# First shared pair started among the last weighted sums, the late low parts moved to GpSimd, the last routing cut in pieces

## The diff under test

- The first shared pair's `rows_back(0)`, `split_rows(0)`, `low_rows(0)` and `up(0)` move into the last items of the attention's list; the PSUM banks are put in another order so that psX and psH lie where the exponentials' banks were. `rows_back(1)` follows that list.
- The low parts of the last seven weight units go from VectorE to GpSimd, after the late items there and ahead of its eight scatters; the slots of their high parts on ScalarE go from i = 0, 1, 3, 4 to i = 1, 2, 3, 4.
- The last routing runs in eight pieces rather than four, over 15 slots rather than 11; its `rank` goes from slot (3, first) to (3, second), its `list` from (4, first) to (5, first).
- The scatters of the third quarter that lay behind the start of the last head group's sixth step go behind the late `cp` items on GpSimd.
- The loads of the first three late weight units wait for the last scores rather than the last weighted sum; each early shared pair waits for the scatters of its own quarter alone.

```diff
-    steps += [[("gate", b, q)], [("route", b, q)], [("rank", b, q)], [("list", 1)]]
+    steps += [[("gate", b, q)], [("route", b, q)], [("hits", b, q)], [("shares", b, q)], [("rank", b, q)],
+              [("counts", 1)], [("tiles", 1)], [("list", 1)]]
...
+def scatters_last(seq):
+
+    first = seq.index(("st", NK - 1, 5, 0))
+    late = [item for item in seq[first:] if item[0] == "scat"]
+    return [item for n, item in enumerate(seq) if n < first or item[0] != "scat"], late
...
-SLOTS = dict(zip([(i, second) for i in range(-2, 3) for second in range(2)][:9] + [(3, 0), (4, 0)], STEPS_LATE))
+SLOTS = dict(zip([(i, second) for i in range(-2, 6) for second in range(2)], STEPS_LATE))
...
-LAST_AT = {0: LASTU[0:2], 1: LASTU[2:4], 3: LASTU[4:6], 4: LASTU[6:]}
+LAST_AT = {1: LASTU[0:2], 2: LASTU[2:4], 3: LASTU[4:6], 4: LASTU[6:]}
...
+            sp.wait_ge(s_T, T_NO[LAST_ST])
+            for u in LASTU[0:3]:
+                load_weights(u)
             sp.wait_ge(s_pv, len(PV_NO))
-            for u in LASTU[0:4]:
-                load_weights(u)
+            load_weights(LASTU[3])
...
+            left = list(SCAT_LATE)
             for item in LATE:
                 run(item)
+                if item[0] == "cp" and left:
+                    run(left.pop(0))
+            for item in left:
+                run(item)
+            for n, u in enumerate(LASTU):
+                hi, lo, raw = weight_part(u)
+                pool.wait_ge(s_whi2, n + 1)
+                nc.gpsimd.tensor_tensor(lo, raw, hi.bitcast(F32), ALU.subtract).then_inc(s_wlo2, 1)
...
+            for item in SEQ:
+                if item == LAST_EVAC:
+                    act.wait_ge(s_pv, last_pv(0))
+                    split_rows(0)
+                run(item)
...
-                for u in LAST_AT.get(i, ()):
-                    hi, lo, raw = weight_part(u)
-                    dve.wait_ge(s_whi2, LASTU.index(u) + 1)
-                    nc.vector.tensor_tensor(lo, raw, hi.bitcast(F32), ALU.subtract).then_inc(s_wlo2, 1)
...
-                    if n == 0 or n >= EARLY:
-                        for h in range(GROUPS - 1 if n == 0 else GROUPS):
-                            dve.wait_ge(s_scat[h], 16 * TH * TOPK)
+                    dve.wait_ge(s_scat[2 * n // TH], 16 * TH * TOPK)
...
+                if item == LAST_NORM:
+                    dve.wait_ge(s_pv, last_pv(1))
+                    low_rows(0)
...
+            for item in SEQ:
+                if item == LAST_PV:
+                    pe.wait_ge(s_Tfree, BEFORE_LATE["T"])
+                    rows_back(0)
+                if item == LAST_NORM:
+                    up(0)
+                run(item)
+            rows_back(1)
```

More of the change, by code:

```diff
@@ L454, in rows_steps @@
                       if 0 <= s - lag < TH])
-    steps += [[("gate", b, q)], [("route", b, q)], [("rank", b, q)], [("list", 1)]]
-    return steps
-SEQ = plan()
+    steps += [[("gate", b, q)], [("route", b, q)], [("hits", b, q)], [("shares", b, q)], [("rank", b, q)],
+              [("counts", 1)], [("tiles", 1)], [("list", 1)]]
+    return steps
+def scatters_last(seq):
+    first = seq.index(("st", NK - 1, 5, 0))
+    late = [item for item in seq[first:] if item[0] == "scat"]
+    return [item for n, item in enumerate(seq) if n < first or item[0] != "scat"], late
+SEQ, SCAT_LATE = scatters_last(plan())
+LAST_PV, LAST_EVAC, LAST_NORM = [[i for i in SEQ if i[0] == kind][-1] for kind in ("pv", "evac", "norm")]
+LAST_ST = [i for i in SEQ if i[0] == "st"][-1]
 STEPS_LATE = rows_steps()
 LATE = [item for step in STEPS_LATE for item in step]
-SLOTS = dict(zip([(i, second) for i in range(-2, 3) for second in range(2)][:9] + [(3, 0), (4, 0)], STEPS_LATE))
+SLOTS = dict(zip([(i, second) for i in range(-2, 6) for second in range(2)], STEPS_LATE))
 def late(i, second):
@@ L479, with last_pv @@
 PV_NO, EVAC_NO = count("pv"), count("evac")
+def last_pv(slot):
+    return max(n for n in PV_NO.values() if (n - 1) % NPROB == slot)
 PROJ_NO, CP_NO, LN_NO = count("proj"), count("cp"), count("ln")
@@ L653, in attention_moe @@
         psR = pb("psR", [P, HALF], F32, moe)
+        psR2 = pb("psR2", [P, HALF], F32, moe)
+        psY = pb("psY", [P, 2, HALF], F32, moe)
         psX = pb("psX", [P, 2, KC, P], F32, moe)
@@ L656, in attention_moe @@
         psG = pb("psG", [P, 2, 2, P], F32, moe)
-        psR2 = pb("psR2", [P, HALF], F32, moe)
-        psY = pb("psY", [P, 2, HALF], F32, moe)
         moe.close()
@@ L1198, in run @@
                         nc.scalar.copy(hi, raw).then_inc(s_whi, 1)
-            for item in SEQ:
-                run(item)
             def split_rows(m):
@@ L1255, in _ @@
                     scaled(i - 2)
-                if i + 2 < NPAIR:
+                if 0 < i + 2 < NPAIR:
                     split_rows(i + 2)
@@ L1301, in _, with route_hits, route_shares @@
             link(nc.vector.tensor_scalar(gb_b[:, :], gb_b[:, :], 0.5, None, ALU.add))
+            def route_hits(tiles):
+                idf = x1row[:, tiles, ID]
+                link(nc.vector.tensor_tensor(
+                    hit[:, :, :, :], iota_b[:, :].unsqueeze(1).unsqueeze(1).to_broadcast([P, TH, TOPK, NE]),
+                    idf.unsqueeze(3).to_broadcast([P, TH, TOPK, NE]), ALU.is_equal))
+                with nc.allow_low_precision("0 or 1 and their sums below 2, exact in bf16"):
+                    nc.vector.tensor_reduce(out=pick[:, :, :], in_=hit[:, :, :, :].rearrange("p i k e -> p i e k"),
+                                            op=ALU.add, axis=AX_X).then_inc(s_pick, 1)
+            def route_shares(tiles):
+                link(nc.vector.tensor_reduce(out=tsum[:, :, 0], in_=top[:, :, 0:TOPK], op=ALU.add, axis=AX_X))
+                link(nc.vector.reciprocal(trec[:, :, :], tsum[:, :, :]))
+                nc.vector.scalar_tensor_tensor(out=x1row[:, tiles, WT], in0=top[:, :, 0:TOPK], scalar=0.5,
+                                               in1=trec[:, :, :].to_broadcast([P, TH, TOPK]), op0=ALU.mult, op1=ALU.mult)
             def run(item):
@@ L1403, in run @@
                     link(last)
[L1404 to L1416, removed]
+                    link(nc.vector.tensor_copy(x1row[:, tiles, ID], idx[:, :, 0:TOPK]))
+                    if item not in LATE:
+                        route_hits(tiles)
+                        route_shares(tiles)
+                elif kind in ("hits", "shares"):
+                    _, b, q = item
+                    t0 = tile_of(b, q * TH)
+                    (route_hits if kind == "hits" else route_shares)(slice(t0, t0 + TH))
+                elif kind == "counts":
+                    tile_counts(True)
+                elif kind == "tiles":
+                    tile_rows(True)
                 elif kind == "rank":
@@ L1428, in run @@
                     nc.vector.tensor_copy(slotu[:, h, :, :], slots[:, :, :]).then_inc(s_slot, 1)
-                    if item[1] == B - 1:
-                        tile_list(item)
+                    if item[1] == B - 1 and item not in LATE:
+                        dve.wait_ge(s_Sfree, S_NO[item])
+                        tile_counts(False)
+                        tile_rows(False)
                 elif kind == "list":
@@ L1443, in run, with tile_counts @@
                                             ALU.subtract).then_inc(s_wlob, 1)
-            def tile_list(item):
-                rest_of = item in LATE
-                dve.wait_ge(s_Sfree, S_NO[item])
+            def tile_counts(rest_of):
                 if rest_of:
+                    dve.wait_ge(s_Sfree, S_NO[("rank", B - 1, NHALF - 1)])
                     nc.vector.tensor_copy(BI[:, :], base[0:1, :]).then_inc(s_bi, 1)
@@ L1460, in tile_list, with tile_rows @@
                 link(nc.vector.tensor_tensor_scan(nt[:, 1, :], one16[:, :], nt[:, 0, :], 0.0, ALU.mult, ALU.add))
+            def tile_rows(rest_of):
                 link(nc.vector.tensor_scalar(nt[:, 2, :], nt[:, 1, :], jcol[:, 0:1], None, ALU.is_le))
@@ L1783, in run @@
                     last.then_inc(s_S, 1)
[L1785 to L1790, removed]
             experts = {}
@@ L1867, in down @@
                 last.then_inc(s_down, 1)
+            for item in SEQ:
+                if item == LAST_PV:
[3 more added lines that the diff above has]
+                    up(0)
+                run(item)
+            rows_back(1)
+            pe.wait_ge(s_Sfree, BEFORE_LATE["S"])
+            pe.wait_ge(s_evac, NK)
             for i in range(-2, NPAIR + 1):
-                if i + 2 < NPAIR:
+                if 1 < i + 2 < NPAIR:
                     rows_back(i + 2)
-                if 0 <= i + 1 < NPAIR:
+                if 0 < i + 1 < NPAIR:
                     up(i + 1)
```

## What the kernel has to compute

```python
# x: (2, 1024, 256); 16 query heads of 16, 4 key/value heads; 16 experts, the best 4 of a token
x = layernorm(x + attention(x))                      # causal, with a rotation by head number
scores = sigmoid(x @ gate_w.T) + gate_b
weights, indices = top_k(scores, 4)
weights = weights / weights.sum(-1)
shared = silu(x @ w1s) * (x @ w3s) @ w2s
# for every token and each of its 4 experts e, weighted by weights:
routed = silu((x @ w1[e]) * (x @ w3[e])) @ w2[e]
x = layernorm(x + shared + routed)
```

## The kernel as it stood

| | before |
|---|---|
| median of the runs | 638.4 us |
| the profiled execution's own time | 635.28 us |
| its span | 633.5 us |
| PE (TensorE) busy | 558.7 us, 88% |
| DVE (VectorE) busy | 452.4 us, 71% |
| ACT (ScalarE) busy | 344.0 us, 54% |
| POOL (GpSimd) busy | 299.7 us, 47% |
| PE busy in 350 to 370 us, the end of attention | 11.98 of 20 us, granted clock 0.71 and 0.67 |
| PE busy in 370 to 410 us, the shared pairs | 31.36 of 40 us |
| DVE busy in 390 to 410 us | 19.10 of 20 us |
| PE busy in 420 to 440 us, the first routed pairs | 19.97 of 20 us |

### One profiled run, no edit

The page is one execution under the profiler, slowest core; times in us unless marked ns, Lnnn a source line. Parts: engine busy times, 40 slices in busy tenths (PEclk is TensorE's granted clock), DMA queues, the critical chain, the costliest instruction groups (busy, mean ns, idle before and its releaser), DMA issues.

```text
span 633.5 us, 12293 instructions
## 1 busy us (share of the span) xinstructions
PE 558.7 (88%) x3790; PEld 369.0 (58%) x3790; DVE 452.4 (71%) x1143; ACT 344.0 (54%) x759; POOL 299.7 (47%) x461
## 2 busy tenths in 40 slices
PE   3879999999789999998998688699879999999771
PEld 3534553463324544344442167599879999999650
DVE  5175877988578889998884057977657777776583
ACT  2216666776448776754678436345545655555222
POOL 3103355531831234557636630437777777777231
PEclk9879999999889999989999779899999999999996
DMA  4552491410811244112101134255444433441393
GB/s 129 81 111 51 103 245 44 81 39 2 189 37 45 54 68 69 53 47 80 62 24 49 69 115 121 69 150 166 142 139 125 147 116 102 123 123 68 146 403 115
DMA packets 53742, 64.96 MB, mean 103 GB/s; under 512 B 8123, under 2 KB 47438, under 8 KB 53680
## 3 DMA queue, kind: packets, MB, share of 16 engines
q1 hardware_dynamic: 46160, 46.45, 28.9%
q0 software_dynamic: 7104, 17.60, 8.0%
q10 hardware_dynamic: 416, 0.13, 0.1%
HBM read 32.49 MB, written 25.76 MB: 92 GB/s over the span
## 4 chain that ended last, share of the span: by engine, by line
PE 56%; DVE 13%; issue 10%; POOL 10%; DMA 4%; ACT 4%; SPq 1%; another core or an unknown queue 1%; POOLq 0%; ACTq 0%; DVEq 0%
PE psS L1664 9%; PE psO L1649 9%; PE psT L1634 9%; PE psH L1839 8%; DVE MX L1334 4%; PE psS L1725 4%; POOL y_scratch L1074 4%; POOL xs_scratch L996 3%; PE psS L1669 2%; ACT prob L1113 2%; PE psX L1807 2%; PE psG L1850 2%; PE psS L1735 1%; POOL prs L1066 1%; PE psS L1749 1%
## 5 line engine op out<-in xcount | busy, mean ns | idle before, releaser
L1113 ACT ACTIVATE prob<-psT 128x512 f32<-128x512 f32 (+3 forms) x384 | 162.8, 496 | 72.9 <-PE psT L1634 61.6
L1334 DVE TENSOR_REDUCE MX<-psS 128x1 f32<-128x512 f32 (+3 forms) x344 | 182.7, 595 | 20.4 <-PE psS L1664 6.3
L1634 PE MATMUL psT<-QS,KS 98*128 98x512 bf16 (+3 forms) x384 | 109.9, 340 | 11.1 <-ACT prob L1113 5.9
L1664 PE MATMUL psS<-KS,QS 96*128 96x512 bf16 (+3 forms) x384 | 108.2, 339 | 4.0 <-DVE MX L1334 1.8
L1074 POOL DMA_INDIRECT y_scratch<-ys,dst x80 | 81.2, 1015 | 37.0 <-POOL dst L1067 18.7
L1025 POOL TENSOR_SCALAR_AFFINE_SELECT prob<-prob 128x512 f32<-128x512 f32 x64 | 40.7, 639 | 103.6 <-ACT prob L1113 101.4
L1649 PE MATMUL psO<-prob,V 128*32 128x512 f32 (+3 forms) x768 | 84.7, 517 | 2.1 <-POOL prob L1025 1.6
L1839 PE MATMUL psH<-wU,xh 128*128 (+1 forms) x384 | 81.8, 335 | 0.9 <-issue 0.8
L996 POOL DMA_INDIRECT xs_scratch<-x1row,slotu x64 | 64.1, 1001 | 36.9 <-DVE slotu L1428 19.7
L1634 PEld LDWEIGHTS psT<-QS,KS 98*128 98x128 bf16 x384 | 34.5, 99 | 71.1 <-ACT prob L1113 44.5
L1664 PEld LDWEIGHTS psS<-KS,QS 96*128 96x128 bf16 x384 | 36.3, 100 | 56.0 <-DVE MX L1334 30.2
(11 more groups left out here) (250 smaller groups left out, 1001.9 us busy)
## 6 DMA issues: line engine op xcount, KB each, us to landing
xs<-xs_scratch SPq DMA_DIRECT2D x80, 134.0 KB
y<-y_scratch SPq DMA_DIRECT2D x16, 512.0 KB, 10.7
QS<-qp SPq DMA_DIRECT2D x48, 128.0 KB, 4.6
wU_raw<-in_L_ffn_w_routed_dram SPq DMA_DIRECT2D x32, 176.0 KB, 3.3
xs_scratch<-padrow SPq DMA_DIRECT2D x1, 2144.0 KB
xs_scratch<-padrow SPq DMA_DIRECT2D x16, 134.0 KB
x1row<-in_L_attn_x_dram SPq DMA_DIRECT2D x4, 512.0 KB, 6.3
out_dram<-x1row SPq DMA_DIRECT2D x8, 256.0 KB, 4.3
```

The costliest lines, as they stand in the source:

```text
L1113: nc.scalar.activation(prob[:, step % NPROB, h, 0:HALF - c0], ps[:, 0:HALF - c0], ACT.Exp).then_inc(s_Tfree, 1)
L1334: nc.vector.tensor_reduce(out=MX[:, c0 // HALF, heads[0]:heads[-1] + 1, i - TH * q], in_=src, op=ALU.max, axis=AX_X).then_inc(s_Sfree, 1)
L1634: mm(ps[:, 0:HALF - c0], KS[b][:, g, j * P:(j + 1) * P], QS[:, QAT[(k // 2) % NSLOT], g % 2 * G + h, c0:HALF], start=True, stop=True).then ...
L1664: last = mm(ps[:, e * dist:e * dist + cols], QS[0:ROWS, QAT[(k // 2) % NSLOT], g % 2 * G + h, (i - TH * q) * P:(i - TH * q + 1) * P], KS[b ...
```

## Forecast, written ahead of the run

Shared pairs wait for VectorE; from the first send GpSimd (POOL) sets the pace. Most of the 11 us gain is lost on POOL: 638.4 - 5 = 633.4, taken as 633.8 for scatter delays between layernorm powers; range 629.5 to 639.0 us.

## On the chip

New time over old: 1.0062, so slower.

The changed kernel takes 642.08 us (median; 638.51 to 649.79) where the kernel before takes 638.34: the ratio is 1.0062, with a 95% interval of 1.0040 to 1.0084. It is slower by 0.6%, about 4 us. The longest run, 649.79 us, had a granted clock of 0.932, the lowest of all, and isn't in the ratio.

The account below looks back on a forecast made before the run.

Parts of the forecast that it names:

- a shift of 5 us to the earlier: From GpSimd's first send on: the send comes near 421 instead of 426.18, and this phase merely shifts by 5 us.
- 6 us off VectorE: Where shared pairs give way to routed ones: seven low parts of about 0.85 us leave VectorE.
- the shared pairs shorten by 11 us: Shared pairs, said to wait for VectorE, shorten so that the first routed pair starts near 401.5 instead of 413.00.
- the end of the last one at 401.5 us: On GpSimd: low parts of 1.70 us each, the last following ScalarE's iteration 4 split; eight scatters start only about 1 us earlier.
- 13 us of idle time on GpSimd: Ahead of GpSimd's first send at 426.18: idle 13 us that shrink, bringing the send near 421.
- the low parts took 1.7 us each on GpSimd: Late weights' low parts on GpSimd: 1.70 us each.
- GpSimd set the pace: From the first send on, GpSimd bounds the kernel at 5.29 us from one scatter to the next until all eight are out.
- the early first pair brought little: At attention's end: one pair's rows and products done there bring little at once, since the output rows then wait behind them.
- The way to a slower kernel that the forecast named: Latency-bound late rows do not shorten; last low part near 409, scatters with chooses end near 422, about 641 us; slower: 0.14.

## Review

### Why the prediction was wrong

The forecast was 633.8 us, 4.6 us faster, from a sum whose main term is a shift of 5 us to the earlier of everything from GpSimd's first send on; the kernel became 3.7 us slower, and in the traces that send came 7.2 us later. The main cause is the move of the seven low parts of the late weights from VectorE to GpSimd: with them alone put back on VectorE the changed kernel took 635.93 us, and the kernel before with that move alone took 646.54 us; the kernel before took 639.26 us beside them, so that is 0.41% less and 1.2% more. It costs in two ways.

First, VectorE was not relieved. The forecast took 6 us off VectorE and let the shared pairs shorten by 11 us, with the first routed pair at 401.5 us. This step failed: it started at 411.13. The seven low parts of 0.85 us had left VectorE, but while GpSimd worked on them, some of VectorE's other instructions took up to 1.5 us longer. The timeline of after, POOL's low parts (x2 is two merged) and VectorE's instructions beside them:

```profile
388.01 3.52 POOL L1081 TENSOR_TENSOR wU<-wU_raw,wU 128x704 fp32r<-128x704 f32 x2 [2.49 <-ACT wU L1302]
...
389.89 1.93 DVE L1555 SCALAR_TENSOR_TENSOR w<-t,z 128x96 f32<-128x96 f32 x2
...
394.30 3.34 POOL L1081 TENSOR_TENSOR wU<-wU_raw,wU 128x704 fp32r<-128x704 f32 x2 [2.76 <-ACT wU L1302]
...
394.83 1.20 DVE L1452 CAST x1row<-idx 128x16 f32<-128x16 uint32 x1
...
396.07 0.69 DVE L1562 TENSOR_TENSOR gl<-psG,gh 128x512 fp32r<-128x512 f32 x1
...
396.68 1.24 DVE L1336 TENSOR_TENSOR hit<-iota_b,x1row 128x256 f32<-128x256 f32 x1
```

The same instructions before, when GpSimd was idle:

```profile
392.22 0.42 DVE L1508 SCALAR_TENSOR_TENSOR w<-t,z 128x96 f32<-128x96 f32 x2
...
395.65 0.17 DVE L1405 CAST x1row<-idx 128x16 f32<-128x16 uint32 x1
...
395.86 0.42 DVE L1406 TENSOR_TENSOR hit<-iota_b,x1row 128x256 f32<-128x256 f32 x1
...
397.33 0.68 DVE L1515 TENSOR_TENSOR gl<-psG,gh 128x512 fp32r<-128x512 f32 x1
```

A cast of 128x16 takes 1.20 us instead of 0.17, the compare that writes `hit` 1.24 instead of 0.42. Over seven such rows (0.72, 1.93, 1.20, 1.24, 0.59, 1.12, 1.30 us, against 0.42, 0.42, 0.17, 0.42, 0.41, 0.18, 0.17) VectorE lost 5.9 us, as much as the low parts had cost it (5.95 us); 3.9 us of it fell on the five rows with two inputs in SBUF, 2.0 us on the two casts. The subtraction that writes `gl` takes 0.69 us against 0.68: one of its inputs lies in PSUM. The Trainium skill, page "SBUF — State Buffer", section "Who interferes with whom", says that a VectorE instruction with two SBUF inputs contends with a GpSimd instruction that reads SBUF, not with one that only writes it, and calls the port pair that the two engines share an exclusive lock. The trace agrees: with the low parts replaced by fills of the same tile, which read nothing, the compare took 0.41 us. The cast has one input and waited too, 1.20 us beside a low part and 0.59 beside a fill.

How much of the 11 us there was to have, the run with these fills shows (ScalarE's splits one iteration earlier as well): the first routed pair started at 401.46 us, 26.4 us after the second shared pair's products, against 35.4 before, 33.4 in the changed kernel and 31.1 with the earlier splits alone. So a relief of nearly that size, 9 us, was reached only with the low parts' reads gone and the last split earlier. Even there the first send came 48.6 us after the second pair's products, as before, with a stop of ScalarE of 6.64 us, whose releaser the profile doesn't name, in its chain of waits; the kernel took 634.71 us against 635.98 for the kernel before (ratio 0.9979, 0.9949 to 1.0009). That an earlier first routed pair brings the first send forward is thus not shown by any run.

Second, GpSimd's own order. The forecast did see that the eight scatters stand behind the low parts, and put the end of the last one at 401.5 us, so that the scatters would start 1 us earlier. This step failed too: it ended at 410.05, behind ScalarE's last split, which started at 407.54: the pairs had hardly shortened, so iteration 4 came no earlier. The scatters started at 410.21 instead of 402.53, the first send at 433.34 instead of 426.18 (the forecast had 421). With ScalarE's splits, and so the low parts, one iteration earlier, the scatters started at 406.61 and the kernel took 639.57 us, even with before (ratio 1.0007, 0.9975 to 1.0039). Measured from the second pair's products, the scatters started after 32.4 us in the changed kernel, after 28.8 with the earlier splits and after 24.0 with fills as well; before it was 24.9. By these traces, one of each, 3.6 us are the place in the queue and 4.8 us the hold-up of VectorE; a part of the 4.8 may come from the fills' being shorter (9.8 us in all against 11.7).

The forecast also read 13 us of idle time on GpSimd ahead of its first send. That is the whole stretch from 412.83 to 426.18; four `choose` run in it, and the idle stretches between them add up to 9.0 us (1.70, 2.38, 2.91 and 1.98).

What held: the low parts took 1.7 us each on GpSimd; from the first send on GpSimd set the pace, 5.26 us from one scatter to the next, so that a delay at its start went through to the last scatter, 7.2 us at either; and the early first pair brought little: the ratio to before is 1.0062 with it and 1.0058 (1.0023 to 1.0094) without. The way to a slower kernel that the forecast named (low parts ending near 409 us, 641 us in all) is nearly what happened; it had been given a chance of 0.14, and its reason was not the latency of the late rows but the two engines in each other's way and the place of the last low part.

Left open: the changed kernel with the low parts put back is 3.3 us faster than before, yet counted from the second pair's products its last scatter comes 1.9 us later (90.3 us against 88.5). In its trace these products start at 374.43 us against 377.62, but that can be the draw of one trace: the changed kernel runs the same instructions up to there and started them at 377.77. The first shared pair's products ran at a clock that gave 0.88 us for four in the one trace and 1.41 us in the other, and the granted clock from 350 to 370 us was 0.91 against 0.74. Which part of the change gives the 3.3 us is not shown.

### What to carry to other kernels

To relieve VectorE by GpSimd, look at what both read: here VectorE's instructions with two inputs in SBUF took up to 3.23 us rather than 0.42 while GpSimd's subtractions read SBUF, and 5.9 us came back where 6.0 had been moved. And look at what stands behind the moved work in GpSimd's order; here it was the scatters, on which the pace of the next 60 us (410 to 473) hung. An early end that a forecast gives to moved work must not rest on the very relief that the move is to bring.

### What the runs showed beside that

ScalarE stood still during the scatters of the last quarter for a reason that the profile doesn't name. In after, ScalarE and VectorE both go on at 421.8 us, about 1.4 us after the eighth scatter ended (420.39):

```profile
421.75 0.76 DVE L1583 SCALAR_TENSOR_TENSOR x1row<-psY,x1row 128x256 f32<-128x256 f32 x2 [4.76 <-remote]
...
421.81 0.58 ACT L1234 CAST xh<-psX 128x512 fp32r<-128x512 f32 x1 [5.83 <-remote]
```

ScalarE's input had been in psX since 416.3. Similar stops of ScalarE were 3.14 us before (until 414.19; the eighth scatter ended at 412.81), 4.62 us in the kernel before with the low parts on GpSimd, 5.83 without the early first pair, 7.53 with the splits earlier and 6.75 with the fills, in the last case until 1.6 us after the last of the eight scatters; with the low parts on VectorE there was none. In after the fourth routed pair's gather landed 3 us after the stop, so the stop was not what bound PE there. With the splits earlier and with the fills it was: the chain of waits runs through it, and PE's second routed pair started at 419.57 and 411.93 us, behind it. The row of the fills:

```profile
410.68 0.45 ACT L1243 COPY h<-psH 128x352 f32<-128x352 f32 x1 [6.75 <-remote]
```

What these two runs would have taken without it is not shown, and its cause was not tried.
